# The second graph's sort and lists moved into the first edge loop, and ScalarE's copy of the next turned tile moved ahead of storing a tile

**Trace summary.** How to read it: one execution, slowest core, us unless ns; L and a number is a source line. 1 busy time by engine, 2 the same in 40 slices (tenths; PEclk the granted TensorE clock), 3 DMA queues, 4 the chain that set the end, 5 groups by cost and what they waited for, 6 DMA issues and landing times.

```text
span 3421.9 us, 57102 instructions
## 1 busy us (share of the span) xinstructions
PE 2362.1 (69%) x10441; PEld 1616.6 (47%) x10441; DVE 1976.8 (58%) x5031; ACT 1177.7 (34%) x3626; POOL 2011.5 (59%) x2064
## 2 busy tenths in 40 slices
PE   2752377777777777771546888888888889888820
PEld 1431244444444444441435666666666666666520
DVE  8687466666666666666913444444444444444459
ACT  1431133333333333330323444444444444444410
POOL 1000577777777777750037777777777777777500
PEclk9565588888888889885557999999999999999955
DMA  7102444444444444433342222222222222222259
GB/s 199 36 22 48 122 136 132 131 134 132 133 136 133 134 131 133 131 99 78 90 78 43 55 58 54 53 53 54 53 58 57 55 53 53 53 53 54 46 118 267
DMA packets 251424, 312.79 MB, mean 91 GB/s; under 512 B 105388, under 2 KB 196912, under 8 KB 251178
## 3 DMA queue, kind: packets, MB, share of 16 engines
q1 hardware_dynamic: 171402, 177.20, 19.1%
q0 software_dynamic: 79808, 133.69, 18.0%
HBM read 255.31 MB, written 54.14 MB: 90 GB/s over the span
## 4 chain that ended last, share of the span: by engine, by line
POOL 32%; PE 25%; issue 14%; DVE 12%; DMA 3%; ACT 2%; ACTq 1%; DVEq 1%; SPq 1%; POOLq 0%
POOL LOOP L665 32%; PE BANK L1010 16%; PE BANK L970 5%; DVE X L1623 2%; PE BANK L980 1%; DVE FW L1400 1%; DVE RM L1402 1%; PE BANK L935 1%; PE BANK L1029 1%; DVE LOOP L1543 1%; DVE XLR L1396 1%; ACTq L765 1%; ACT XS L804 1%; DVE LOOP L1373 1%; DMA LOOP<-g_table,IDXB 1%
## 5 line engine op out<-in xcount | busy, mean ns | idle before, releaser
L665 POOL DMA_INDIRECT LOOP<-f_table,IDXB x1136 | 1122.0, 988 | 351.2 <-issue 344.1
L665 POOL DMA_INDIRECT LOOP<-g_table,IDXB x880 | 847.9, 964 | 300.2 <-issue 265.6
L1010 PE MATMUL BANK<-LOOP 128*128 128x96 f32 (+1 forms) x4032 | 946.3, 367 | 70.2 <-DVE LOOP L1386 48.3
L1010 PEld LDWEIGHTS BANK<-LOOP 128*128 128x128 f32 x4032 | 665.0, 207 | 277.4 <-issue 144.2
L1396 DVE SCALAR_TENSOR_TENSOR XLR<-XS 32x256 f32<-32x256 f32 (+1 forms) x126 | 52.7, 418 | 743.2 <-ACT XS L804 743.2
L774 ACT ACTIVATE LOOP<-BANK 32x24 f32<-32x24 f32 (+1 forms) x1008 | 268.6, 272 | 543.5 <-PE BANK L1010 531.6
L1019 PE MATMUL BANK<-BODY,LOOP 128*128 (+1 forms) x1088 | 397.5, 486 | 0.0
L766 ACT ACTIVATE LOOP<-ERS 125x12 bf16 (+1 forms) x1008 | 218.2, 217 | 407.8 <-issue 383.2
L1386 DVE TENSOR_TENSOR LOOP<-LOOP,BANK 125x24 f32 x568 | 100.8, 177 | 407.4 <-ACT LOOP L774 340.3
L1373 DVE TENSOR_TENSOR LOOP<-LOOP,BANK 128x512 f32<-128x512 f32 x440 | 297.4, 676 | 0.2 <-ACT LOOP L817 0.2
L980 PE MATMUL BANK<-IDF,EC 128*32 128x128 f32 (+1 forms) x504 | 90.7, 309 | 232.1 <-ACT EC L800 232.1
(11 more groups left out here) (265 smaller groups left out, 3009.3 us busy)
## 6 DMA issues: line engine op xcount, KB each, us to landing
LOOP<-local_rows SPq DMA_DIRECT2D x126, 512.0 KB
y_rows<-ELR SPq DMA_DIRECT2D x68, 375.0 KB
LOOP<-f_table,IDXB POOLq DMA_INDIRECT x1136
BODY<-y_rows SPq DMA_DIRECT2D x18, 896.0 KB
LOOP<-g_table,IDXB POOLq DMA_INDIRECT x880
g_table<-LOOP SPq DMA_DIRECT2D x50, 128.9 KB
LOOP<-y_rows SPq DMA_DIRECT2D x7, 896.0 KB
cont_table<-BODY SPq DMA_DIRECT2D x10, 595.0 KB
```

Of the source, the lines that this page charges most:

```text
L665: pool.indirect_dma_start(out=R[gat][:, a.r, k, s, 0:gat.W0], out_offset=None, in_=table[gat], in_offset=bass.IndirectOffsetOnAxis(ap=IDXB ...
L1010: last = pe.matmul(BANK[:, op_bank(gat, s), 0:n], S[:, s % 4, k, :], rows, start=(k == 0), stop=(k == 1))
```

**Starting point.**

- time, median of 3: 3418.77 us (3417.49 to 3421.46)
- profiled execution: 3424.01 us, span 3421.9 us
- TensorE (PE) busy: 2362.1 us, 69% of the span
- VectorE (DVE) busy: 1976.8 us, 58%
- GpSimd (POOL) busy: 2011.5 us, 59%
- ScalarE (ACT) busy: 1177.7 us, 34%
- granted TensorE clock, mean: 0.824
- chain that ended last: POOL 32%, PE 25%, issue 14%, DVE 12%, DMA 3%

**Task.**

```python
def gat(x, src, dst, W, a_left, a_right):      # 8 heads of 32; loops added to src, dst
    Wh = (x @ W.T).reshape(N, H, C)
    e = leaky_relu(einsum(Wh, a_left)[src] + einsum(Wh, a_right)[dst])
    e_exp = exp(e - segment_max(e, dst)[dst])
    alpha = e_exp / (segment_sum(e_exp, dst)[dst] + 1e-16)
    return segment_sum(Wh[src] * alpha[:, :, None], dst)

def ffn(x, ...):                               # M = 6250 nodes, 4 experts, 4 heads of 4
    h = x @ W_gat                              # the same attention over edge_index
    scores = layernorm(agg + b_gat).reshape(M, 4, 4).mean(1)
    w, i = softmax(top_k(scores, 2))
    return sum_e g_e * (gelu(x @ W1[e] + b1[e]) @ W2[e] + b2[e])

x = x + gat(layernorm(x), src, dst, ...)
x = x + ffn(layernorm(x), ..., edge_index)
```

**Modification.** The sort's levels 1 to 7 and one step of level 8 stay in the setup; the other 124 steps, the 14 turns, the row counts and the five lists of the second graph go to the groups of the first edge loop, by a fixed plan. The plan needs each group written out, so this loop is no longer a hardware loop. The keys and lists of the second graph lie in the first 35 tiles of X, which are loaded again after the loop. The loop's sums go round three PSUM banks instead of four; bank 4 is for the turns. The first layer's scales are made in two parts (15 and 35 tiles), and its lists between the tiles of the projection. BODY is cleared whole by GpSimd. In both projections ScalarE copies turned tile t + 1 and normalizes tile t + 3 before it stores tile t. Loads are reordered: projection weights before x, edges after it.

```diff
+X_PARTS = [0, 15, 50]
+LOOP_LEVEL = 8
+FIRST_LISTS = 24
+KEPT = 35
+def plan_sort():
+    sizes = [[3] * 8 + [2]]
+    for level in range(ROW_BITS + 1, ALL_BITS + 1):
+        k = level - ROW_BITS
+        sizes.append([[1], [2], [3], [2, 2], [3, 2], [3, 3], [3, 2, 2]][k - 1])
+        sizes.append([3, 3, 2, 2] if k < 5 else [4, 3, 3])
+    steps, switches = {}, {}
+    done, o = steps_before(LOOP_LEVEL) + 1, 0
+    for n, parts in enumerate(sizes):
+        for size in parts:
+            steps[o] = range(done, done + size)
+            done, o = done + size, o + 1
+        if n < 2 * (ALL_BITS - ROW_BITS):
+            switches[o - 1] = n
+    return steps, switches, o
+SORT_STEPS, SWITCHES, SORT_END = plan_sort()
+FIRST_BLOCK = SORT_END + 3
...
 # all_steps, first graph
-                with eng.Fori(1, (gat.NG - 3) // 2) as i:
-                    step(i, 1, False, False)
-                    step(i, 2, False, False)
-                for o in (gat.NG - 2, gat.NG - 1):
+                for o in range(3, gat.NG):
                     step(0, o, False, o == gat.NG - 1)
-            return 4 + s % 4 if gat is GNN else 2 + s % 2
+            return 5 + (a.g + s) % 3 if gat is GNN else 2 + s % 2
...
 # SyncE, after the first loop
+                for t in range(0, KEPT, XL):
+                    in_two(sp, X[0:NT, t:t + XL, :], x_tiles[:, t:t + XL, :], x_reloaded)
...
 # GpSimd, ahead of a group's gathers
+                    if gat is GNN and o in BLOCK_AT:
+                        if o == FIRST_BLOCK:
+                            pool.wait_ge(f_rows_ready, 32)
+                            pool.wait_ge(rows_named, 2)
+                        fetch_rows(FFN, BLOCK_AT[o])
...
 # ScalarE, first projection
-            def four(i, n, more):
-                for r in range(n):
-                    copy_turned(4 * i + r, r % 2)
-                    if more or r < n - 2:
-                        normalize(0, 4 * i + r + 2, r % 2)
-                    stage_out(i, r)
+            def four(i):
+                for r in range(4):
+                    t = 4 * i + r
+                    if not (isinstance(t, int) and t + 1 >= TILES):
+                        copy_turned(t + 1, (r + 1) % 2)
+                    if not (isinstance(t, int) and t + 3 >= TILES):
+                        normalize(0, t + 3, (r + 1) % 2)
+                    if not (isinstance(t, int) and t >= TILES):
+                        stage_out(i, r)
 # ScalarE, second projection
             for t in range(TILES):
-                keep_turned(t)
-                normalize_next(t + 2)
+                if t + 1 < TILES:
+                    keep_turned(t + 1)
+                normalize_next(t + 3)
                 keep_projection(t)
 # ScalarE, between the sums of a group
+                        if gat is GNN and n in (2, 5):
+                            if o in SWITCHES:
+                                sort_switch(SWITCHES[o], n // 5)
+                            if o in BLOCK_AT:
+                                copy_f_lists(BLOCK_AT[o], n // 5)
 # TensorE, between the sums of a group
+                        if gat is GNN and n in (1, 4):
+                            if o in SWITCHES:
+                                sort_switch(SWITCHES[o], n // 4)
+                            if o == SORT_END and n == 1:
+                                count_f_rows()
+                            if o in BLOCK_AT:
+                                turn_f_lists(BLOCK_AT[o], n // 4)
+            def sort_switch(n, h):
+                level = ROW_BITS + 1 + n // 2
                 steps_done = steps_before(level) + (level - ROW_BITS if n % 2 else 0)
+                keys = KBX[(level - ROW_BITS) % 2] if n % 2 else KAX[1 if level == ROW_BITS + 1 else 0]
+                pe.wait_ge(half_sorted[h], 2 * steps_done)
+                wait(pe, half_copied[1 - h], 2 * (n + h))
+                for c in range(4):
+                    last = pe.transpose(BANK[:, 4, c * P:(c + 1) * P], half_of(keys, h)[:, c * P:(c + 1) * P], IDF[:, :])
+                last.then_inc(half_turned[h], 1)
 # VectorE, ahead of a group's softmax
+                    if gat is GNN:
+                        for done in SORT_STEPS.get(o, ()):
+                            sort_step(done)
+                        if o == SORT_END:
+                            unpack_sorted()
+                            rows_below(1, ADJF, FLF[:, :], P, EPP // SLOT)
+                        if o == SORT_END + 1:
+                            name_rows(1, FFN)
+                            set_edges(FFN)
+                        if o in BLOCK_AT:
+                            unpack_lists(FFN, BLOCK_AT[o])
                     softmax(gat, a)
```

More of the change, by code:

```diff
@@ L61, with steps_before @@
 RING = 9
+X_PARTS = [0, 15, 50]
 LN_PARTS = [0, 20, 40, 50]
+FIRST_LN, LAST_LN = len(X_PARTS) - 1, len(X_PARTS) + len(LN_PARTS) - 2
+LOOP_LEVEL = 8
+FIRST_LISTS = 24
+KEPT = 35
 assert GNN.NG % 2 == 1 and FFN.NG == 3 + EXPERTS * UB and TILES % CH == 0
 assert ALL_BITS - ROW_BITS == 7 and TILES % 4 == 2
+def steps_before(level):
+    return sum(range(1, level))
+def plan_sort():
[12 more added lines that the diff above has]
+            switches[o - 1] = n
+    assert done == steps_before(ALL_BITS + 1)
+    return steps, switches, o
+SORT_STEPS, SWITCHES, SORT_END = plan_sort()
+FIRST_BLOCK = SORT_END + 3
+BLOCK_AT = {FIRST_BLOCK + b: b for b in range(FFN.NB)}
+assert FIRST_BLOCK + FFN.NB < GNN.NG
 def build(nc, x, src, dst, g_w, a_left, a_right, w_gat, att_src, att_dst, b_gat, ln_gamma, ln_beta,
@@ L464, in _ @@
                                      a.rearrange("h (c one) -> (h c) one", one=1)[b * P:(b + 1) * P, :]).then_inc(proj_w_loaded, 16)
+                for t in range(0, TILES, XL):
+                    in_two(sp, X[0:NT, t:t + XL, :], x_tiles[:, t:t + XL, :], x_loaded[t // XL])
+                for k in range(2):
+                    sp.dma_start(KB[k].bitcast(i32), e2[k]).then_inc(f_edges_loaded, 16)
                 sp.dma_start(WF[:, :, 0:16], w_gat.rearrange("(k p) n -> p k n", p=P)).then_inc(f_weights_loaded, 16)
@@ L495, in table_rows, with store_lists @@
                     sp.dma_start(table[GNN][bass.ds(4 * NT * i + NT * r, NT), :], STG[0:NT, r, 0:GNN.W0]).then_inc(table_written[r], 16)
-                with sp.Fori(0, TILES // 4) as i:
+                def store_lists(gat, b):
+                    n = b if gat is GNN else GNN.NB + b
+                    sp.wait_ge(list_unpacked, n + 1)
+                    sp.dma_start(local_rows[gat][b * P:(b + 1) * P, :], LB[gat][:, n % 4, :]).then_inc(list_stored[n % 2], 16)
+                    sp.dma_start(start_rows[gat][b * P:(b + 1) * P, :, :],
+                                 PS[gat][:, n % 4, :].unsqueeze(1).to_broadcast([P, gat.H, SLOT + 2])).then_inc(list_stored[n % 2], 16)
+                with sp.Fori(0, FIRST_LISTS // 4 + 1) as i:
+                    for r in range(4):
+                        table_rows(i, r)
+                for b in range(GNN.NB):
+                    store_lists(GNN, b)
+                    for r in range(4):
+                        table_rows(FIRST_LISTS // 4 + 1 + b, r)
+                with sp.Fori(FIRST_LISTS // 4 + 1 + GNN.NB, TILES // 4) as i:
                     for r in range(4):
@@ L500, in _ @@
                     table_rows(TILES // 4, r)
[L502 to L511, removed]
                 for k in range(2):
-                    sp.wait_ge(list_stored[k], 32 * ((BLOCKS + 1 - k) // 2))
+                    sp.wait_ge(list_stored[k], 32 * (GNN.NB // 2))
                 sp.wait_ge(lists_ready, 1)
@@ L569, in step @@
                             store_outputs(units_of(gat, i, o)[1])
+                        if gat is GNN and o == SORT_END:
+                            sp.wait_ge(f_sorted, 1)
+                            for k, rows in enumerate((f_src_rows, f_dst_rows)):
+                                sp.dma_start(rows[0:F_EDGES // SLOT, :].rearrange("(p r) e -> p (r e)", p=P), KBX[k].bitcast(i32)).then_inc(f_rows_ready, 16)
+                        if gat is GNN and o in BLOCK_AT:
+                            store_lists(FFN, BLOCK_AT[o])
                         if not is_last:
@@ L586, in _ @@
                 load_cont(GNN)
+                for k in range(2):
+                    sp.wait_ge(list_stored[k], 32 * ((BLOCKS + 1 - k) // 2))
+                sp.wait_ge(list_turned, GNN.NB + 2 * FFN.NB)
+                for t in range(0, KEPT, XL):
+                    in_two(sp, X[0:NT, t:t + XL, :], x_tiles[:, t:t + XL, :], x_reloaded)
                 ct = cont_table[GNN][0:N_NODES, :].rearrange("(t p) w -> p t w", p=NT)
@@ L638, in _, with fetch_rows @@
             pool.memset(ZT[:, :, :], 0.0).then_inc(zeros_set, 1)
-            pool.memset(BODY[:, SETUP_END:TILES * GNN.W], 0.0).then_inc(body_cleared, 1)
-            pool.memset(TBS[GNN][:, :, :, :, :], 0.0).then_inc(blocks_cleared, 1)
[L642 to L650, removed]
+            pool.wait_ge(rows_written, 96)
```

(220 more changed lines are left out.)

215 lines of the change are left out of this document (65 added, 150 removed).

**Predicted.** The prediction took the projection to set the first loop's start, with TensorE busy and VectorE waiting in its groups: 3419 - 216 + 37 + 15 - 3 = 3252 us, said as 3242 us for hidden transposes, range 3200 to 3285 us.

**Effect.** The kernel now needs 5.6% less time.

The changed kernel takes 3227.7 us (median of 4, 3222.42 to 3230.34) against 3418.13 us for the kernel before (3416.91 to 3421.46): a ratio of 0.944, 95% interval 0.9427 to 0.9454. It is 190 us faster. The forecast was 3242 us, with 3200 to 3285 us as the range.

A forecast was written before the change was run, and what follows sets the result against it.

The forecast's parts named there:

- The sort in the wait: First edge loop: 124 moved sort steps, 176 us of VectorE, mostly free where VectorE waits 5.18 us for the logits.
- a term for groups of four steps: First edge loop: groups with four sort steps, put at 15 us together with lists and row counts.
- What sets the loop's start: Setup: projection of 50 tiles, about 2.5 us each from about 35 us, sets the start at 165 us, 216 us removed.
- ScalarE's copy ahead: Both projections: tile copied one ahead takes about 2.5 us, against 3.11 us; the second projection returns about 3 us.
- TensorE's turns: First edge loop: new transposes are paid, 2.6 us for the eight of a switch, 37 us for 14 switches.
- The reload of X: After the first edge loop: reloading 35 tiles of X hides behind the merge.
- The strongest way to the other side: First loop: sort steps and turns chain, groups stretch 4.3 us, switches 5 us more; 307 us, about 3510 us; slower 0.02.
- 15 us for lists and long groups: First edge loop: lists, row counts and groups with four steps add 15 us.
- 10 us for hidden transposes: First edge loop: some of TensorE's new transposes will hide, taking the forecast from 3252 to 3242 us.

**Why the prediction was right, and which of its steps were wrong.**

The main cause of the 190 us is that the first edge loop starts 209.3 us earlier (171.65 us instead of 380.96 us), while the 124 sort steps that moved into it cost it only 16.2 us. They are nearly free because of their place. Before, VectorE waited 5.1 to 5.2 us in nearly every group for the logits; three steps take 4.3 us of that. With the same steps put behind the softmax the first loop grew by 163.7 us and the kernel took 3390.04 us; with the steps left out it took 3212.15 us, against 3227.7 us with them. The 209.3 us are split only as far as the copy ahead goes (31.8 us, below). The 124 moved steps are about 176 us of VectorE's setup, at 1.42 us a step; what the reordered loads, the scales in two parts and the clearing by GpSimd share in the earlier start was not tried one by one.

- **The sort in the wait.** The prediction held that most of the 176 us of moved steps would be free in VectorE's wait for the logits. Right: 16.2 of 177 us are paid, 0.3 us a group, where its sum had a term for groups of four steps alone. Groups of four steps leave no wait at all, most groups of three 0.6 to 1.5 us.

- **What sets the loop's start.** The prediction said the projection, 50 tiles of 2.5 us from 35 us on, ending near 160 us, with VectorE's steps and lists beside it, and a start at 165 us. The start was 171.65 us, but it came that close by luck, as this step was wrong twice. First, the projection starts at 24 us and a tile takes about 1.13 us where nothing blocks it (1.6 us on average from 78 us on), but it stands still for 45.57 us, because its table stores are issued behind 42 stores of zeros, at 75.10 us. These errors nearly cancel; the last product was done at 150 us. Second, VectorE is the last to finish: it waits 49.07 us for a square root (for the scales of tiles 15 to 49) that ScalarE holds back behind the blocked tiles, and sorts afterwards. With the setup's sort moved into that wait the loop started at 156.91 us and the kernel took 3211.31 us. That the order of the zero stores causes the standstill is read from the trace; it was not tried with another order.

- **ScalarE's copy ahead.** That ScalarE copies turned tile t + 1 before it stores tile t was counted as 2.5 us a tile instead of 3.11 us in the setup, and as 3 us in the second projection. The 3.11 us were read in a stretch at a granted clock of 0.50; at 1.00 the kernel before took 2.02 to 2.09 us a tile, and the kernel after 1.13 us. With ScalarE's old order put back the kernel took 3270.68 us, 43 us more: the start went to 203.45 us, because VectorE waited longer for the square root of the scales and for the first graph's lists, which TensorE turns between the tiles, and the stretch between the loops grew by 8.5 us. So 43 of the 190 us hang on the copy ahead, and the second projection's 3 us were too few: 8.5 us by this run, of the 10.4 us by which that stretch got shorter. The granted clock went with the order: in the setup before it was 0.50 (1.2 GHz) from 77 to 110 us, in which TensorE was busy for 26.3 us with waits between the tiles; after it was 1.00 (2.4 GHz) from 88 to 110 us, busy for 21.0 us of 22. With the old order put back it was 0.73 in that stretch, busy for 15.8 us.

- **TensorE's turns.** The prediction paid 2.6 us for each of 14 turns of the sort's keys (eight transposes each), 37 us, from two transposes that took 0.66 us. Four back to back take 0.60 to 0.77 us, so a turn is about 1.4 us of TensorE, and groups with one were about 1 us longer. That they are paid was right; their price was not. With 15 us for lists and long groups the prediction had 52 us for the loop's growth; it was 31.7 us, of which 16.2 us are the sort steps.

- **The reload of X.** Said to hide, and it does: SyncE issues it right behind the load of the cut runs, at 1364.12 us, VectorE first reads X at 1421.90 us without a wait, and the stretch up to the second loop got shorter.

- **The strongest way to the other side.** A chain of waits between sort and turns that stretches every group by 4.3 us didn't come: groups with a turn grew by about 1 us. The price of the full steps is real, though: behind the softmax they lengthen the loop by 163.7 us.

By the measured terms the sum is 3419 - 209.3 + 31.7 - 10.4 = 3231 us, 3 us from the median. So the forecast of 3242 us holds three misses that partly offset each other: 6.7 us too much off the start, 10.3 us too much on the loop (42 us, once its 10 us for hidden transposes are taken off) and 7.4 us too little off the stretch between the loops. The 9.7 us that the profiled execution also saved behind the start of the second loop stay open: the same code took from 1659.6 to 1666.9 us in the five profiles with the change, and 1669.3 us before.

**What to carry to other kernels.**

A wait of an engine that comes back in every turn of a loop is room for other work, but only in that very place: count the wait per turn, fill it up to a little less than its length, and put the work ahead of the instruction that waits. Work taken out of a setup moves the start only to the end of the next chain, so follow each engine's own order there; a wait in the middle of one (49 us here) is room as well. A store that frees a buffer should not be queued behind stores that nobody waits for yet; this last is read from the trace here and was not tried.

**What the runs showed of the hardware that was not expected.**

A small cast on VectorE stood still while GpSimd cleared a large tile. It takes 0.28 us alone. In the kernel after it took 9.89 us and ended as the clearing did; in the kernel with the setup's sort moved, where it began later, 5.29 us, and again it ended with the clearing. These are GpSimd's and VectorE's timelines of the first, then of the second kernel:

```profile
107.53 11.46 POOL L705 MEMSET BODY<- 128x13600 f32 x1
...
109.26 9.89 DVE L1402 CAST LOOP<-LOOP 128x256 f32<-128x256 int32 x1
119.07 0.33 DVE L1403 TENSOR_SCALAR LOOP<-LOOP,C 128x256 f32<-128x256 int32 x1
...
123.52 0.28 DVE L1402 CAST LOOP<-LOOP 128x256 f32<-128x256 int32 x1
```

```profile
106.26 11.46 POOL L705 MEMSET BODY<- 128x13600 f32 x1
...
112.58 5.29 DVE L1405 CAST LOOP<-LOOP 128x256 f32<-128x256 int32 x1
```

The clearing ends at 107.53 + 11.46 = 118.99 us, and the cast ends at 119.15 us; in the second kernel it ends at 106.26 + 11.46 = 117.72 us, and the cast at 117.87 us. The kernel before shows it too: at its start a cast of 128x128 took 12.37 us and ended at 14.46 us, GpSimd's last clearing there at 14.37 us. In the kernel after, where GpSimd's clearings there end at 3.19 us, the same cast took 1.19 us. In the kernel after the 9.89 us stand in VectorE's chain that sets the loop's start; as an estimate up to 9.6 us of that start (9.89 - 0.28) come from them, which was not tried.

The Trainium skill, page "SBUF — State Buffer", section "Who interferes with whom", says that a cast on VectorE can use a pair of ports that it shares with GpSimd, and that whichever comes first holds the pair for its whole instruction while the other blocks. The two traces agree, with 9.89 and 5.29 us for a cast of 0.28 us.
